# TensorE's program as a loop over groups, with operands staged by ScalarE

**Profiler page.** How to read it: one execution, slowest core, us unless ns; L and a number is a source line. 1 busy time by engine, 2 the same in 40 slices (tenths; PEclk the granted TensorE clock), 3 DMA queues, 4 the chain that set the end, 5 groups by cost and what they waited for, 6 DMA issues and landing times.

```text
span 98.0 us, 1604 instructions
## 1 busy us (share of the span) xinstructions
PE 82.3 (84%) x678; PEld 30.2 (31%) x678; DVE 56.7 (58%) x62; ACT 27.3 (28%) x44; POOL 4.0 (4%) x8
## 2 busy tenths in 40 slices
PE   0069969999999999999998798779877987799960
PEld 0068952212833272323331131112111221123410
DVE  5022379429298508976556655675557555853860
ACT  0502241302623311222422222222222222227720
POOL 3000000003900000000000000000000000000000
PEclk9999999999999999999999999999999999999999
DMA  1999999999999999999999999999999999999974
GB/s 33 391 406 425 425 421 421 421 415 421 411 428 428 421 425 421 408 425 421 415 425 428 415 421 421 421 421 411 415 418 428 425 421 421 411 400 390 395 300 130
DMA packets 6876, 38.96 MB, mean 398 GB/s; under 512 B 805, under 2 KB 1125, under 8 KB 2646
## 3 DMA queue, kind: packets, MB, share of 16 engines
q1 hardware_dynamic: 6784, 38.77, 96.4%
q10 hardware_dynamic: 86, 0.10, 0.3%
HBM read 36.77 MB, written 2.10 MB: 397 GB/s over the span
## 4 chain that ended last, share of the span: by engine, by line
DMA 59%; PE 29%; DVE 8%; issue 1%; DVEq 1%
DMA raw<-in_mask_Bx4096x_ik_dram 54%; PE acc L391 7%; DVE sgn L282 6%; PE acc L386 5%; DMA x<-in_L_cond_W_dram 5%; PE gat L433 4%; PE acc L350 2%; PE acc L347 2%; PE mix L365 2%; PE mix L406 2%; PE acc L365 1%; PE acc L348 1%; DVE y L300 1%; PE mix L423 1%; PE gat L365 1%
## 5 line engine op out<-in xcount | busy, mean ns | idle before, releaser
L282 DVE TENSOR_SCALAR sgn<-raw,twice_c,minus_c 128x2048 f32<-128x2048 int32 x30 | 39.7, 1342 | 18.6 <-DMA raw<-in_mask_Bx4096x_ik_dram 18.6
L391 PE MATMUL acc<-sgn,xT 128*32 128x512 f32 (+1 forms) x256 | 33.6, 590 | 5.7 <-DVE sgn L282 5.7
L386 PE MATMUL acc<-wT,xT 128*32 128x512 f32 (+1 forms) x256 | 32.8, 586 | 0.9 <-DVE xT L270 0.9
L209 ACT ACTIVATE x<-acc 128x512 f32<-128x512 f32 x31 | 18.5, 598 | 51.3 <-PE acc L391 51.2
L391 PEld LDWEIGHTS acc<-sgn,xT 128*32 128x32 f32 x256 | 7.1, 109 | 28.3 <-DVE sgn L282 19.4
L386 PEld LDWEIGHTS acc<-wT,xT 128*32 128x32 f32 x256 | 8.0, 110 | 20.1 <-issue 20.0
L406 PE MATMUL mix<-x,w2r 128*32 128x512 f32 x62 | 8.4, 594 | 0.0
L347 PE MATMUL acc<-ident,x 128*128 128x128 f32 x8 | 2.7, 429 | 5.9 <-DMA x<-in_L_cond_W_dram 5.9
L300 DVE SCALAR_TENSOR_TENSOR y<-bias_all,w2r,mix 128x512 f32<-128x512 f32 (+1 forms) x8 | 5.9, 743 | 1.9 <-PE mix L406 1.9
L177 POOL TENSOR_TENSOR w2r<-w,ident_c 128x1024 f32<-128x1024 f32 x1 | 3.2, 3212 | 22.0 <-DVE w L295 22.0
L347 PEld LDWEIGHTS acc<-ident,x 128*128 128x128 f32 x8 | 2.2, 323 | 5.8 <-issue 5.8
(11 more groups left out here) (47 smaller groups left out, 33.7 us busy)
## 6 DMA issues: line engine op xcount, KB each, us to landing
raw<-in_mask_Bx4096x_ik_dram SPq DMA_DIRECT2D x30, 1024.0 KB, 18.5
sgn<-in_x_dram SPq DMA_DIRECT2D x2, 1024.0 KB, 11.1
out_dram<-y SPq DMA_DIRECT2D x7, 256.0 KB, 9.0
raw<-in_mask_Bx4096x_ik_dram SPq DMA_DIRECT2D x3, 512.0 KB, 17.4
x<-in_L_cond_W_dram SPq DMA_DIRECT2D x1, 1024.0 KB, 5.0
raw<-in_mask_Bx4096x_ik_dram SPq DMA_DIRECT2D x1, 256.0 KB, 17.6
raw<-in_mask_Bx4096x_ik_dram SPq DMA_DIRECT2D x2, 128.0 KB, 17.4
out_dram<-y SPq DMA_DIRECT2D x1, 192.0 KB, 2.1
```

What stands on the lines that cost most here:

```text
L209: nc.scalar.activation(x1[:, b % SLOTS, :], acc[j][:, :], ACT.Copy).then_inc(x1_ready, 1)
L282: nc.vector.tensor_scalar(sgn[:, b % SLOTS, :], raw[:, b % SLOTS, :], twice_c[:, b:b + 1], minus_c[:, b:b + 1], ALU.mult, ALU.add).then_in ...
L386: nc.tensor.matmul(bank[S * t:S * t + S, 0:w], x_of(g, j, t), wT[:, D * t + lo:D * t + lo + w], start=True, stop=False)
L391: return nc.tensor.matmul(bank[S * t:S * t + S, 0:w], x_of(g, j, t), sgn[:, slot, D * t + lo:D * t + lo + w], start=False, stop=True)
```

**Timings so far.**

| | before |
|---|---|
| time, median of 3 runs | 99.8 us (99.72 to 99.93) |
| profiled execution: its own time | 99.79 us |
| profiled execution: its span | 98.0 us |
| TensorE, matmuls busy | 82.3 us (84%), 678 instructions |
| VectorE busy | 56.7 us (58%) |
| ScalarE busy | 27.3 us (28%) |
| data queue q1, share of 16 DMA engines | 96.4%, 38.77 MB |
| instruction queues q8 and q14 | 6 packets, 0.09 MB |
| TensorE's mean granted clock | 0.999 of full speed |

**Task.**

```python
# x [32,32,512], condB_coeff [32], itok [32] in 0..15, mask int32 [32,512,512], W [512,512], b [512], weights [16,32,32]
sign = (2 * mask - 1).astype(float32)                      # per sample, 512 x 512
x = x + einsum('bsi,oi->bso', x, W) + b + einsum('bsi,bio->bso', x, sign) * coeff[:, None, None]
x = x + einsum('bct,bcd->bdt', x, weights[itok])           # per sample, 32 x 32
```

**Patch.** TensorE's seven middle groups become one loop body of four samples and one second stage, placed ahead of the opening code in the program; the opening code begins at a block of 256 instructions. So that the loop body has the same addresses on each pass, ScalarE copies each sample's slice of x to `x_now` and each group's matrices to `w2_now`; the converted masks have 4 slots in place of 8, and the second stage one bank in place of two. Both halves of x are loaded ahead of the masks, and the opening code transposes all of x and gathers the matrices ahead of the first sample. The column sums are computed in the loop, once for each group. Only the last mask is split, into two halves, which VectorE converts.

The core of the diff, without blank lines, new semaphore names, and the removed lines of TensorE's opening and of its unrolled program, which stand in the kernel above:

```diff
@@ -61,19 +66,20 @@
             return ctx.enter_context(nc.semaphore(name))
         raw = sb("raw", [P, SLOTS, T * D], I32)
-        sgn = sb("sgn", [P, SLOTS, T * D])
-        x_in = sgn[:, SLOTS - 2:SLOTS, :]
+        sgn = sb("sgn", [P, BG, T * D])
+        x_in = sb("x_in", [P, 2, T * D])
         xT = sb("xT", [P, T, B * S])
-        x1 = sb("x1", [P, SLOTS, D])
-        w_in = x1[:, 0:T, :]
-        cw = x1[:, T:T + C * C // D, :].rearrange("n a e -> n (a e)")
+        x1 = sb("x1", [P, BG, D])
         y = sb("y", [P, G, D])
+        w_in = y[:, 0:T, :]
+        cw = y[:, T:T + C * C // D, :].rearrange("n a e -> n (a e)")
         wT = sb("wT", [P, T * D])
         w2 = sb("w2", [P, B, C])
-        w2r = sb("w2r", [P, G, BG * C + 1])
+        w2r = sb("w2r", [P, G, BG * C])
+        x_now = sb("x_now", [P, BG, T * S])
+        w2_now = sb("w2_now", [P, BG * C])
         ident = sb("ident", [P, P])
         ident_c = sb("ident_c", [P, C])
...
-        mix = [pb(f"mix{n}", [P, D]) for n in range(2)]
+        mix = pb("mix", [P, D])
+        spare = pb("spare", [P, D])
-        xtr = [[mix[1], acc[0], acc[1], acc[2]], [mix[1], gat[0], gat[1], mix[0]]]
+        xtr = [[spare, acc[0], acc[1], acc[2]], [acc[3], spare, acc[0], acc[1]]]
...
@@ -136,28 +142,29 @@
         def _(sp):
             def load_mask(b):
                 if b >= SLOTS:
-                    sp.wait_ge(signs, b - SLOTS + 1)
+                    sp.wait_ge(signs, 2 * (b - SLOTS) + 2)
                 sp.dma_start(raw[:, b % SLOTS, :], mask_v[b, :, :]).then_inc(mask_landed[b % SLOTS], 16)
             def store(g):
-                sp.wait_ge(y_ready, g + 1)
+                sp.wait_ge(y_ready, MIX_FREE + g + 1)
                 sp.dma_start(out_v[g, :, :], y[:, g, :]).then_inc(stored, 16)
             sp.dma_start(w_in, w_v).then_inc(w_landed, 16)
             sp.dma_start(x_in[:, 0, :], x_v[0, :, :]).then_inc(x_landed[0], 16)
-            for b in range(B - 2):
+            sp.dma_start(x_in[:, 1, :], x_v[1, :, :]).then_inc(x_landed[1], 16)
+            for b in range(B - 1):
                 load_mask(b)
-                if b == 2:
-                    sp.dma_start(x_in[:, 1, :], x_v[1, :, :]).then_inc(x_landed[1], 16)
-            for n, (j, lo, hi) in enumerate(PIECES):
-                sp.wait_ge(signs, B - SLOTS - BG + j + 1)
-                sp.dma_start(raw[:, BG + j, lo:hi], mask_v[BG * LAST + j, :, lo:hi]).then_inc(piece_landed[n], 16)
+            sp.wait_ge(signs, 2 * (B - 1 - SLOTS) + 2)
+            for n in range(2):
+                lo = 2 * D * n
+                sp.dma_start(raw[:, SLOTS - 1, lo:lo + 2 * D], mask_v[B - 1, :, lo:lo + 2 * D])\
+                    .then_inc(half_landed[n], 16)
             for g in range(LAST):
                 store(g)
-            sp.wait_ge(y_ready, LAST + 1)
+            sp.wait_ge(y_ready, MIX_FREE + LAST + 1)
             sp.dma_start(out_v[LAST, 0:P - S, :], y[0:P - S, LAST, :]).then_inc(last_stored, 16)
-            sp.wait_ge(y_ready, LAST + 2)
+            sp.wait_ge(y_ready, MIX_FREE + LAST + 2)
             sp.dma_start(out_v[LAST, P - S:P, 0:HALF], y[P - S:P, LAST, 0:HALF]).then_inc(last_stored, 16)
             sp.wait_ge(last_stored, 48)
...
@@ -195,47 +202,47 @@
                 act.wait_ge(xtr_done, T * n + t + 1)
                 nc.scalar.activation(xT[:, t, D * n:D * n + D], xtr[n][t][:, :], ACT.Copy).then_inc(xT_act, 1)
-            copy_x(0, 0)
-            copy_x(0, 2)
+            for n in range(2):
+                copy_x(n, 0)
+                copy_x(n, 2)
             act.wait_ge(bias_done, 1)
-            nc.scalar.activation(bias_all[:, :], mix[0][:, :], ACT.Copy).then_inc(bias_ready, 1)
+            nc.scalar.activation(bias_all[:, :], mix[:, :], ACT.Copy).then_inc(bias_ready, 1)
+            def stage(b):
+                nc.scalar.activation(x_now[:, b % BG, :].rearrange("p (t s) -> p t s", t=T),
+                                     xT[:, :, S * b:S * b + S], ACT.Copy).then_inc(staged, 1)
             def evacuate(b):
                 g, j = b // BG, b % BG
                 act.wait_ge(acc_done, b + 1)
-                if j == 0 and g >= 2:
-                    act.wait_ge(mix_done, g - 1)
-                nc.scalar.activation(x1[:, b % SLOTS, :], acc[j][:, :], ACT.Copy).then_inc(x1_ready, 1)
-            def convert_piece(n, lo, hi):
-                j = PIECES[n][0]
-                b = BG * LAST + j
-                act.wait_ge(piece_landed[n], 16)
-                act.wait_ge(acc_done, b - SLOTS + 1)
-                nc.scalar.activation(sgn[:, BG + j, lo:hi], raw[:, BG + j, lo:hi], ACT.Identity,
-                                     bias=minus_c[:, b:b + 1], scale=twice_c[:, b:b + 1]).then_inc(signs_act, 1)
-            for b in range(3):
+                if j == 0 and g > 0:
+                    act.wait_ge(mix_done, g)
+                nc.scalar.activation(x1[:, j, :], acc[j][:, :], ACT.Copy).then_inc(x1_ready, 1)
+            act.wait_ge(xT_act, 4)
+            act.wait_ge(xT_dve, 4)
+            for b in range(BG):
+                stage(b)
+            for b in range(B - 1):
                 evacuate(b)
-            copy_x(1, 0)
-            copy_x(1, 2)
-            for b in range(3, B - 3):
-                evacuate(b)
-            convert_piece(0, 0, 2 * D)
-            evacuate(B - 3)
-            convert_piece(2, 0, D)
-            convert_piece(4, 3 * D, 3 * D + HALF)
-            evacuate(B - 2)
+                if b + BG < B:
+                    stage(b + BG)
+                if b % BG == 0:
+                    act.wait_ge(w2_ready, 1)
+                    nc.scalar.activation(w2_now[:, :], w2r[:, b // BG, :], ACT.Copy).then_inc(staged_w2, 1)
             act.wait_ge(acc_done, B)
-            nc.scalar.activation(x1[:, SLOTS - 1, 0:HALF], acc[3][:, 0:HALF], ACT.Copy).then_inc(x1_ready, 1)
-            act.wait_ge(acc_done, B + 1)
-            nc.scalar.activation(x1[:, SLOTS - 1, HALF:D], gat[0][:, 0:HALF], ACT.Copy).then_inc(x1_ready, 1)
-            act.wait_ge(y_ready, LAST + 3)
+            for lo in (0, HALF):
+                nc.scalar.activation(x1[:, BG - 1, lo:lo + HALF], acc[3][:, lo:lo + HALF], ACT.Copy)\
+                    .then_inc(x1_ready, 1)
+            act.wait_ge(y_ready, MIX_FREE + LAST + 3)
             act.dma_start(out_v[LAST, P - S:P, HALF:D], y[P - S:P, LAST, HALF:D]).then_inc(last_stored, 16)
...
-            copy_x(0, 1)
-            copy_x(0, 3)
             def convert(b):
                 dve.wait_ge(mask_landed[b % SLOTS], 16 * (b // SLOTS) + 16)
-                if b >= SLOTS:
-                    dve.wait_ge(acc_done, b - SLOTS + 1)
-                elif b >= SLOTS - 2:
-                    dve.wait_ge(xtr_done, T * (b - SLOTS + 3))
-                nc.vector.tensor_scalar(sgn[:, b % SLOTS, :], raw[:, b % SLOTS, :], twice_c[:, b:b + 1],
-                                        minus_c[:, b:b + 1], ALU.mult, ALU.add).then_inc(signs, 1)
-            def convert_piece(n, lo, hi):
-                j = PIECES[n][0]
-                b = BG * LAST + j
-                dve.wait_ge(piece_landed[n], 16)
-                dve.wait_ge(acc_done, b - SLOTS + 1)
-                nc.vector.tensor_scalar(sgn[:, BG + j, lo:hi], raw[:, BG + j, lo:hi], twice_c[:, b:b + 1],
-                                        minus_c[:, b:b + 1], ALU.mult, ALU.add).then_inc(signs, 1)
+                if b >= BG:
+                    dve.wait_ge(acc_done, b - BG + 1)
+                nc.vector.tensor_scalar(sgn[:, b % BG, :], raw[:, b % SLOTS, :], twice_c[:, b:b + 1],
+                                        minus_c[:, b:b + 1], ALU.mult, ALU.add).then_inc(signs, 2)
+            def convert_half(n):
+                lo = 2 * D * n
+                dve.wait_ge(half_landed[n], 16)
+                dve.wait_ge(acc_done, B - BG)
+                nc.vector.tensor_scalar(sgn[:, BG - 1, lo:lo + 2 * D], raw[:, SLOTS - 1, lo:lo + 2 * D],
+                                        twice_c[:, B - 1:B], minus_c[:, B - 1:B], ALU.mult, ALU.add)\
+                    .then_inc(signs, 1)
             def turn_weights(n):
                 dve.wait_ge(gather_done, 1)
@@ -296,40 +297,33 @@
                     w2[:, :, n * NCOND:n * NCOND + NCOND].rearrange("p b d -> p d b"),
                     gat[n][:, :].rearrange("p (d c) -> p d c", c=C)).then_inc(w2_turned, 1)
             def finish(g, bank, p0, p1, lo, hi):
                 nc.vector.scalar_tensor_tensor(y[p0:p1, g, lo:hi], bias_all[p0:p1, lo:hi],
-                                               w2r[p0:p1, g, BG * C:BG * C + 1], bank,
-                                               ALU.mult, ALU.add).then_inc(y_ready, 1)
-            dve.wait_ge(coeff_ready, 2)
-            for b in range(3):
-                convert(b)
+                                               gat[0][p0:p1, 0:1], bank, ALU.mult, ALU.add).then_inc(y_ready, 1)
+            copy_x(0, 1)
+            copy_x(0, 3)
             turn_weights(0)
```

(244 more changed lines are left out.)

11 lines of the change are left out of this document (removed).

**After the run.** Slower: a run takes 1.2% more time than it did.

| | before | after |
|---|---|---|
| time, median of 6 runs each | 99.9 us | 101.06 us (101.01 to 101.41) |
| ratio to before | 1 | 1.0118 (95% interval 1.009 to 1.0146) |
| profiled execution: own time and span | 99.79 and 98.0 us | 101.36 and 99.5 us |
| TensorE, matmuls busy | 82.3 us | 84.2 us |
| ScalarE busy | 27.3 us | 32.6 us |

A forecast was written before the change was run, and what follows sets the result against it. Mask transfers were taken to bound the middle, and the last mask's landing plus an unchanged 4.0 us tail to set the end. 99.8 us less 0.7 us for earlier landing gave 99.1 us, between 97.6 and 102.2.

The forecast's parts named there:

- the upper end: 102.2 us, top of the forecast range; slower by over 0.2% had chance 0.38, with a 1.5 us pass giving 102.6 us.
- The tail is unchanged, 4.0 us: End of kernel, from the last mask's landing to the last store's issue: 4.0 us before and after, so no change.
- the sum: New tail's terms: 0.81 us converting a half, about 1.0 products, 0.75 two copies, 0.5 a product, 0.9 finishing: 4.0 us.
- Masks land 0.7 us earlier, since the loop needs fewer instruction packets: Last mask's landing, at 91.8 us before: instruction packets may be part of some DMA engines' lag; 0.7 us taken as gain.
- The masks bound the middle, and TensorE has slack there: Middle: a group of four masks takes 9.97 us to transfer, TensorE needs 7.74 us, so about 1 us per pass hides.
- the 7.74 us of products: TensorE's work per group in the middle: 8 x 0.86 us of linear and signed products plus 0.86 us second stage.
- the estimate for the sums: Column sums in each of the seven passes on TensorE: about 0.25 us each.
- The end of the third sample near 26.6 us: Opening: gather, transposes of x and staging precede the first sample, which puts the end of sample 2 near 26.6 us.
- A pass that costs 1.5 us would make it slower: Loop: at 1.5 us rather than 0.5, TensorE never catches up; seven passes add 3.5 us, 102.6 us; slower had chance 0.38.

**Why the prediction was wrong.**

It forecast 99.1 us, between 97.6 and 102.2, and a gain of 0.7 us at even odds; the kernel took 101.06 us, 1.2% more than before. Its direction was wrong. That its range held the time was luck: the upper end stood for a slow loop, which did not come.

**The main cause is the end of the kernel.** From the conversion of mask 28 to the last store's issue the changed kernel takes 12.72 us where the kernel before took 11.32, 1.40 us more (mask 28 is the first of the last four). TensorE has more to do there: 9.24 us up to its last signed product in place of 7.66. The last store is issued 1.77 us later, and the span is 1.5 us longer. Two parts of the change account for most of it.

- The last masks in large pieces, converted by VectorE alone, and the last sample in one PSUM bank. Put into the kernel before, with nothing else, they cost 0.86 us (100.60 us, 1.0085 with an interval of 1.0071 to 1.0099) and made its tail 0.66 us longer. Before, the last piece was a 128x256 conversion of 0.41 us with one half-width product behind it; now it is a 0.81 us conversion with two full-width products.
- The column sums, now on TensorE in each group. With the last sample's products already together, computing all the sums once ahead of the loop gave back 0.6 us (101.03 to 100.43 us); in the profiled executions the end is 0.43 us shorter, and the masks land 0.37 us earlier, which no run ties to the sums.

The order of the last products, with the second stage ahead of them, made the tail 0.36 us longer in the profiled execution. 0.66 + 0.43 + 0.36 = 1.45 us, near the 1.40 us to be explained, but the three come from different kernels, and the last was not seen in the times (101.03 against 101.06 us). The two ends meet: the changed kernel with the order and the sums of before keeps a tail 0.61 us longer and is 0.67% slower (0.42 to 0.92), and the kernel before with the new last pieces alone has one 0.66 us longer and is 0.85% slower (0.71 to 0.99).

**"The tail is unchanged, 4.0 us": the step that failed.** It added up conversion, products, copies and finishing steps behind the last landing, as if TensorE stood ready for the last half. It did not. When the last half was converted, at 92.27 + 0.81 = 93.08 us, TensorE was still in the linear product of that sample (to 93.25 us), then did the column sums, and its last signed product ended at 95.50 us, 2.4 us behind the conversion, where the sum had allowed 1.0. The other terms held: 0.81 us for the conversion as forecast, and 2.08 us from the last product to the last store's issue where the sum had 2.15. Measured, the tail from the last piece's conversion is 5.31 us, against 3.69 before. The 4.0 us of before were misread too: the conversion at 91.84 us, on ScalarE, is that of the last piece but one, and VectorE converted the last from 92.12 us on. The chain of the kernel before pointed to the failure: from 85.89 us on TensorE had no pause in it but one of 0.03 us, so what is added there has no idle time to go into.

**"Masks land 0.7 us earlier, since the loop needs fewer instruction packets": failed too.** The 16 KB packets fell from five to two, mask 28 landed 0.3 us later (84.78 against 84.47 us), and the last piece started its conversion 0.15 us later (92.27 against 92.12 us). Some parts of a mask do land behind the others, but this lag does not add up over packets. In the kernel before, all sixteen parts of a mask landed within 0.4 us until the first 16 KB instruction packet started at 25.0 us and took 1.09 us; at the next landing one part was 1.61 us behind the median. Behind the packets of 39.5 and 54.6 us a second and a third part were late, by 1.5 to 1.6 us too: each packet held up another part, and a mask waits for the slowest alone. In the changed kernel two packets came at the start (2.67 and 9.62 us), W landed at 8.0 us in place of 5.7, and two parts were 1.5 and 2.0 us behind to the end. One packet is enough for the whole lag, so fewer of them gain nothing. The Trainium skill ("Runtime: NRT & Kernel Launch", Instruction fetch mechanics) calls the cost of crossing a 16 KiB block of code mostly hidden; on these traces it is hidden from TensorE around the packet of 39.5 us in the kernel before (busy for all of 38.5 to 41.5 us), and not from the data, since in both kernels every later mask is complete only 1.6 to 2.0 us behind its median part. With the jump taken out, the packet came at 28.7 us and did the same, and the time was 100.91 us, which the intervals do not tell from 101.06.

**The masks bound the middle, and TensorE has slack there: right.** Masks are 2.49 us apart in the kernel after as before, and a pass of 8.17 us is shorter than four of them. The pass is 0.43 us longer than the 7.74 us of products, where the estimate for the sums was 0.25.

**The end of the third sample near 26.6 us: 3.4 us too early.** Its last signed products started at 29.08 us and ended near 30, since VectorE, which now copies all of x first, began the first conversion only at 22.99 us (14.43 us before) and took 2.57 us for it in place of 1.34. The late landing of W (8.0 in place of 5.7 us) is not the reason: with the opening code first W landed at 5.7 us, and the first conversion still began at 22.24 us. It did no harm that the times resolve. The busy time of each engine in three stretches (us, PE busy, PEld, DVE, ACT, POOL, clock, DMA share, GB/s) shows that TensorE caught up between 56 and 66 us:

```profile
46.00:56.00 10.00, 10.00 (x98) 3.13 (x90) 7.15 (x7) 4.18 (x11) 0.00 (x0) 1.00 1.01 420
56.00:66.00 10.00, 9.87 (x86) 2.88 (x78) 6.21 (x6) 4.18 (x11) 0.00 (x0) 1.00 1.01 419
66.00:76.00 10.00, 8.97 (x74) 2.73 (x74) 6.22 (x6) 3.38 (x9) 0.00 (x0) 1.00 1.01 422
```

**"A pass that costs 1.5 us would make it slower": the right direction for a wrong reason.** A pass takes 8.17 us as a loop and 8.17 us written out. So the loop costs nothing here. The written-out kernel was slower, 103.45 us, for other reasons: TensorE started only at 11.1 us, the last store was issued 0.58 us later than in the changed kernel, and this store landed 2.68 us behind its issue in place of 1.51.

What stays open: how much of the 1.2% is the later landing of the masks. It was 0.37 us at mask 28's conversion in the profiled execution, but it differs by some tenths between kernels with the same end, and the run on it, with the opening code first, gained no more than the measurement's uncertainty. No run parts the large pieces from the single bank. Nor was the kernel tried with the old pieces and the old sums put back together.

**What to carry to other kernels.**

Where an engine works without a gap up to its last instruction, write down what it still has to do when the last data lands, and in which order: what is added there or moved ahead of the last product makes the tail longer (0.43 us for the column sums here), while in the transfer-bound middle 0.45 us a pass was hidden, and a start 2.3 us earlier gained at most 0.15 us. Check first which piece is really the last to land. Small last pieces, shared between two engines and two PSUM banks, were worth having: going from six pieces to three on one engine, with one bank, cost 0.86 us of 99.7 here. And a loop on the busy engine can be free per pass and still decide, by its layout, when the engine starts.

**What was not expected of the hardware.**

- In the kernels before and after, a 16 KB instruction packet of 1.0 to 1.4 us left one of the sixteen parts of a transfer 1.4 to 2.5 us behind the median, and a lag of 1.4 to 2.0 us stayed to the last mask. Each packet did so to another part, so that one packet costs a mask as much as four: 1.6 us behind the median part behind the first packet of the kernel before, and 1.6 us at its end.
- A loop of 8.17 us a pass on TensorE, with register steps between its products, ran as fast as the same code written out, to 0.01 us.
- With the loop written out behind the jump at the start, TensorE began 4.05 us after its operand had landed.
- An instruction packet that started 0.4 us ahead of the last store's issue went with a landing 2.68 us behind that issue, where it was 1.51 us without one.
